# Attention stage of a two-layer block: equal query rows copied on the chip, and one row of softmax sums stored from GpSimd

## The edit

The order of the query parts in the stack becomes 0, 1, 0, 1, 2, 0, so rows 32 to 63 equal rows 0 to 31. GpSimd loads rows 0 to 31 and 64 to 95 from DRAM, and copies rows 0 to 31 onto 32 to 63 in SBUF, 32 x 2048 values, at the end of the fourth unit of each group; the slot is the one that `table_a` opens one unit later. The loads of a slot have three semaphores now, for keys, the upper query rows and the rest. `table_b` waits for keys alone; `table_a` waits for the rest of the queries and for the copy. The context store is five DMAs issued by GpSimd, 16 rows for each of 4 sequences and one for the four rows of sums, in place of one DMA of 128 rows issued by SyncE.

```diff
-        ctx_d = dram("ctx_d", [H, B, 2 * D, S], F32)
+        ctx_d = dram("ctx_d", [H, B, D + 1, S], F32)
...
-        Q_ORDER, K_ORDER = (0, 1, 2, 0, 1, 0), (0, 0, 0, 1, 1, 2)
-        def load_quarter(eng, r, h, half, slot, done):
+        Q_ORDER, K_ORDER = (0, 1, 0, 1, 2, 0), (0, 0, 1, 1, 0, 2)
+        TWICE = 2 * D
+        def load_quarter(eng, r, h, half, slot, k_done, q_top_done, q_rest_done):
...
-            for row in range(r % 2 * STACK // 2, (r % 2 + 1) * STACK // 2):
+            rows, done = (((0, 1, 2), k_done), ((3, 4, 5), k_done), ((0, 1), q_top_done), ((4, 5), q_rest_done))[r]
+            for row in rows:
                 eng.dma_start(stack[row * D:(row + 1) * D, slot], stack_d[ds(h * D, D), order[row], tokens]).then_inc(done, 16)
...
-            GROUP_LOADS = 16 * (2 * STACK + 1)
+            K_LOADS, Q_LOADS = 16 * (STACK + 1), 32
+            CTX_WRITES = 16 * (HB + 1)
...
(SyncE)
-                        ic, wc = ahead(i, w, -2)
-                        if is_unit(ic, wc) and wc % TPB == TPB - 1:
-                            g = wc // TPB
-                            sp.wait_ge(ctx_copied, 4 * ic + g + 1)
-                            apart(sp)
-                            sp.dma_start(ctx_d[ds(2 * ic + g // 2, 1), (g % 2) * HB:(g % 2 + 1) * HB]
-                                         .rearrange("h b m s -> (h b m) s"), ctx_raw[:, g % 2]
-                                         ).then_inc(ctx_written[g % 2], 16)
...
(GpSimd, at the end of a step, after the copies of the end columns)
+                        if w % TPB == TPB - 1 and is_unit(*ahead(i, w, TPB + 1)):
+                            g = w // TPB
+                            wait_count(pool, q_top_loaded[(g + 2) % 4], Q_LOADS * (i + (2 if g == 3 else 1)))
+                            pool.wait_ge(b_ends_copied, BODY * ib + wb + 1)
+                            apart(pool)
+                            pool.tensor_copy(q6[TWICE:2 * TWICE, (g + 2) % 4], q6[0:TWICE, (g + 2) % 4]).then_inc(q_doubled, 1)
+                            pool.wait_ge(q_doubled, 4 * i + g + 3)
+                            apart(pool)
+                        ic, wc = ahead(i, w, -2)
+                        if is_unit(ic, wc) and wc % TPB == TPB - 1:
+                            g = wc // TPB
+                            pool.wait_ge(ctx_copied, 4 * ic + g + 1)
+                            apart(pool)
+                            own = ctx_d[ds(2 * ic + g // 2, 1), (g % 2) * HB:(g % 2 + 1) * HB].rearrange("h b m s -> (h b) m s")
+                            for j in range(HB):
+                                pool.dma_start(own[j, 0:D], ctx_raw[MV * j:MV * j + D, g % 2]).then_inc(ctx_written[g % 2], 16)
+                            pool.dma_start(own[:, D], ctx_raw[D:P:MV, g % 2]).then_inc(ctx_written[g % 2], 16)
...
(TensorE, table_a)
-                            wait_count(pe, group_loaded[g], GROUP_LOADS * (i + (1 if g else 0)))
+                            wait_count(pe, q_rest_loaded[g], Q_LOADS * (i + (1 if g else 0)))
+                            pe.wait_ge(q_doubled, 4 * i + g + 1)
...
(TensorE, table_b)
-                            wait_count(pe, group_loaded[g], GROUP_LOADS * (i + (1 if g else 0)))
+                            wait_count(pe, k_loaded[g], K_LOADS * (i + (1 if g else 0)))
```

More of the change, by code:

```diff
@@ L297, in _ @@
                             for r in range(TPB):
-                                load_quarter(sp, r, 0, 0, 0, first_loaded)
+                                load_quarter(sp, r, 0, 0, 0, first_loaded, first_loaded, first_loaded)
                         if u:
@@ L315, in _ @@
                     sp.wait_ge(far_stored, 16 * 2 * B)
-                    sp.wait_ge(first_loaded, 16 * (2 * STACK + 3))
+                    sp.wait_ge(first_loaded, 16 * (2 * STACK + 1))
                 @block.gpsimd
@@ L616, in build @@
             ctx_raw = sb(st, "ctx_raw", [P, 2, S])
-            group_loaded = [sem(f"group_loaded{s}") for s in range(4)]
+            k_loaded = [sem(f"k_loaded{s}") for s in range(4)]
+            q_top_loaded = [sem(f"q_top_loaded{s}") for s in range(4)]
+            q_rest_loaded = [sem(f"q_rest_loaded{s}") for s in range(4)]
+            q_doubled = sem("q_doubled")
             head_loaded = [sem("head_loaded0"), sem("head_loaded1")]
@@ L720, in step @@
                             sp.dma_start(written(p2c_d, wb), staged(b_stage, wb % 2, wb % TPB)).then_inc(b_written[wb % 2], 16)
-                        ic, wc = ahead(i, w, -2)
-                        if is_unit(ic, wc) and wc % TPB == TPB - 1:
-                            g = wc // TPB
-                            sp.wait_ge(ctx_copied, 4 * ic + g + 1)
-                            apart(sp)
-                            sp.dma_start(ctx_d[ds(2 * ic + g // 2, 1), (g % 2) * HB:(g % 2 + 1) * HB]
-                                         .rearrange("h b m s -> (h b m) s"), ctx_raw[:, g % 2]
-                                         ).then_inc(ctx_written[g % 2], 16)
                         if isinstance(i, int) and BODY * i + w == UNITS - 1:
-                            sp.wait_ge(ctx_written[0], 16 * UNITS // TPB // 2)
+                            sp.wait_ge(ctx_written[0], CTX_WRITES * UNITS // TPB // 2)
                             for u in range(2):
@@ L740, in _ @@
                     for g in range(2):
-                        sp.wait_ge(ctx_written[g], 16 * UNITS // TPB // 2)
+                        sp.wait_ge(ctx_written[g], CTX_WRITES * UNITS // TPB // 2)
                     sp.wait_ge(first_ctx_loaded[1], 16 * 2 * CC)
@@ L777, in step @@
                             for r in ((0, 1), (2,), (3,), ())[w % TPB]:
-                                load_quarter(pool, r, 2 * i + w // 8 + 1, (w // TPB) % 2, slot, group_loaded[slot])
+                                load_quarter(pool, r, 2 * i + w // 8 + 1, (w // TPB) % 2, slot, k_loaded[slot],
+                                             q_top_loaded[slot], q_rest_loaded[slot])
                         if isinstance(i, int) and i < 0 and w >= BODY - TPB:
                             for r in ((0, 1), (2,), (3,), ())[w % TPB]:
-                                load_quarter(pool, r, 0, 1, 1, group_loaded[1])
+                                load_quarter(pool, r, 0, 1, 1, k_loaded[1], q_top_loaded[1], q_rest_loaded[1])
                         if w % 8 == 0 and is_unit(i, w) and is_unit(*ahead(i, w, 8)):
@@ L947, in step @@
                             act.wait_ge(pv_made, BODY * iv + wv + 1)
-                            wait_count(act, ctx_written[g % 2], 16 * (2 * iv + g // 2))
+                            wait_count(act, ctx_written[g % 2], CTX_WRITES * (2 * iv + g // 2))
                             act.copy(ctx_raw[:, g % 2], bank[CTX_BANK][:]).then_inc(ctx_copied, 1)
```

## The computation

```python
scores = jnp.einsum('bhqd,bhkd->bhqk', q, k) / scale
c2p_att = jnp.einsum('bhqd,hpd->bhqp', q, pos_k)
c2p = jnp.take_along_axis(c2p_att, c2p_pos, axis=-1)        # by relative position
p2c_att = jnp.einsum('bhkd,hpd->bhkp', k, pos_k)
p2c = jnp.swapaxes(jnp.take_along_axis(p2c_att, p2c_pos, axis=-1), -1, -2)
scores = scores + (c2p + p2c) / scale
probs = jax.nn.softmax(scores, axis=-1)
ctx = jnp.einsum('bhqk,bhkd->bhqd', probs, v)
...
out = ctx @ Wo + bo + hidden_states
```

## Where the time went without the edit

| | |
|---|---|
| time, median of 3 | 2499.88 us (2490.81 to 2507.68) |
| the profiled execution's own time | 2498.58 us, its span 2497.0 us |
| busy in the whole span | PE 75%, DVE 65%, ACT 40%, POOL 44% |
| busy in 150 to 1150 us | PE 809.55 us, DVE 709.20 us, ACT 603.87 us, POOL 506.35 us |
| DMA share in 150 to 1150 us | 1.03, at 324 GB/s |
| granted TensorE clock in 150 to 1150 us | 0.94 |
| SyncE's queue, waits in that stretch | 89.8 us for written `p2c_d`, 87.5 us for `a_stage`, 33.4 us for `b_stage`, 11.5 us for fills by GpSimd |

### Profiler output for the unedited kernel

The page is one execution under the profiler, slowest core; times in us unless marked ns, Lnnn a source line. Parts: engine busy times, 40 slices in busy tenths (PEclk is TensorE's granted clock), DMA queues, the critical chain, the costliest instruction groups (busy, mean ns, idle before and its releaser), DMA issues. The chain is left out here.

```text
span 2497.0 us, 47233 instructions
## 1 busy us (share of the span) xinstructions
PE 1876.0 (75%) x13556; PEld 1389.2 (56%) x13557; DVE 1626.7 (65%) x3986; ACT 988.5 (40%) x2034; POOL 1092.3 (44%) x1500
## 2 busy tenths in 40 slices
PE   6868887878878888888489997856246059999862
PEld 3436666767666666666357665433136038887531
DVE  8947776777767676777665553477746974444454
ACT  3436665655656565665132332333002013333100
POOL 4125554454545454553122220266750025555576
PEclk9979999998989999999699998877565559999986
DMA  4689999999999999999321100000002154447444
GB/s 156 214 264 344 337 335 332 311 348 288 341 291 348 299 342 295 345 345 304 93 84 59 43 34 1 0 0 1 0 0 71 63 186 153 156 152 143 120 129 122
DMA packets 298261, 465.05 MB, mean 186 GB/s; under 512 B 39404, under 2 KB 230620, under 8 KB 298076
## 3 DMA queue, kind: packets, MB, share of 16 engines
q1 hardware_dynamic: 267612, 392.20, 48.8%
q0 software_dynamic: 30464, 70.45, 10.9%
HBM read 241.11 MB, written 221.38 MB: 185 GB/s over the span
## 5 line engine op out<-in xcount | busy, mean ns | idle before, releaser
L965 DVE CUSTOM_DVE_ANT_0 c2p<-bank,c2p 128x512 f32<-128x512 f32 x512 | 351.3, 686 | 181.0 <-PE bank L861 173.3
L923 ACT ACTIVATE c2p<-c2p,neg_max 128x512 f32<-128x512 f32 x512 | 371.6, 726 | 11.9 <-DVE neg_max L965 11.9
L974 DVE COPY probsT<-bank 128x512 f32<-128x512 f32 x512 | 351.0, 686 | 5.8 <-PE bank L871 5.4
L938 ACT COPY a_stage<-bank 128x320 f32<-128x320 f32 (+1 forms) x512 | 211.0, 412 | 349.9 <-PE bank L830 305.1
L871 PE MATMUL bank<-ident,c2p 128*128 128x128 f32 x2048 | 317.1, 278 | 1.3 <-ACT c2p L923 0.9
L2162 POOL DMA_INDIRECT p_x_tile<-y_d,p_token x160 | 152.3, 952 | 284.3 <-POOLq L1863 163.1
L842 PE MATMUL bank<-tab,k 96*128 96x320 bf16 (+1 forms) x512 | 159.2, 311 | 144.5 <-DVE b_stage L917 74.9
L871 PEld LDWEIGHTS bank<-ident,c2p 128*128 128x128 f32 x2048 | 259.0, 145 | 10.6 <-issue 2.9
L861 PE MATMUL bank<-ident,p2c 128*128 128x128 f32 x1280 | 232.1, 280 | 0.0
L792 POOL COPY end_c2p<-a_stage 128x4 f32<-128x4 f32 (+1 forms) x128 | 24.8, 194 | 393.0 <-ACT a_stage L938 311.3
L917 DVE COPY b_stage<-bank 128x288 f32<-128x288 f32 (+1 forms) x256 | 119.7, 467 | 111.9 <-PE bank L842 55.0
(11 more groups left out here) (270 smaller groups left out, 3946.7 us busy)
## 6 DMA issues: line engine op xcount, KB each, us to landing
p2c_d<-b_stage SPq DMA_DIRECT2D x64, 640.0 KB, 9.1
c2p_d<-a_stage SPq DMA_DIRECT2D x64, 640.0 KB, 7.2
p2c_d<-b_stage SPq DMA_DIRECT2D x64, 576.0 KB, 8.3
c2p_d<-a_stage SPq DMA_DIRECT2D x64, 576.0 KB, 7.1
p2c<-p2c_d SPq DMA_DIRECT2D x256, 144.0 KB, 6.2
c2p<-c2p_d SPq DMA_DIRECT2D x256, 144.0 KB, 6.4
o_sorted_d<-p_o_pair SPq DMA_DIRECT2D x80, 256.0 KB
p_w_all<-in_experts SPq DMA_DIRECT2D x4, 3072.0 KB, 21.4
```

The source lines that it names most:

```text
L923: act.activation(c2p[:, w % 4, j, :], c2p[:, w % 4, j, :], ACT.Exp, bias=neg_max[:, w % 2, j:j + 1], scale=-1.0).then_inc(exp_done, 1)
L938: act.copy(staged(a_stage, wa % 2, wa % TPB)[:, j, :], bank[A_BANK][:, 0:width(wa % TPB)]).then_inc(a_copied, 1)
L965: dve.tensor_tensor_reduce(c2p[:, w % 4, j, :], bank[S_BANKS[(HB * w + j) % 3]][:], c2p[:, w % 4, j, :], -SCALE, LOWEST, ALU.add, ALU.min, ...
L974: dve.tensor_copy(probsT[:, wp % 2, j], bank[T_BANKS[j % 2]][:].rearrange("p (k q) -> p k q", k=TPB)).then_inc(probsT_copied, 1)
```

## Forecast, written ahead of the run

The prediction took DMA traffic to bound the attention stage: 2500 us less 24 for fewer bytes, less 5 for `table_b`'s query waits, plus 10 let through from added work, gave 2481 us, range 2450 to 2528 us.

## Timing with the edit

Run time went up by 1.5%.

The changed kernel takes 2532.45 us, median of 10 runs (2524.88 to 2540.41), against 2492.64 us for the kernel before on the same chip (10 runs). The ratio is 1.0153, with a 95% interval of 1.0129 to 1.0178: slower by about 38 us by the ratio (40 us between the medians). The forecast was 2481 us, 2450 to 2528, and lies on the other side. The profiled execution took 2525.70 us, with a span of 2524.2 us; it is at the quick end of the ten, so the traces differ by 27 us, less than the medians.

The account below looks back on a forecast made before the run.

Parts of the forecast that it names:

- The attention stage is bound by its DMA traffic: Attention stage, 150 to 1150 us: 248 KB less per group at 321 GB/s, 0.76 us a group, gains about 24 us.
- 5 us more by `table_b` freed of query loads: TensorE at `table_b`: its 50.2 us of waits for query loads go, most turning into other waits; 5 us counted.
- The stop of TensorE, 2.4 us per group, mostly hidden: TensorE at `table_a`, once per group, waiting for the query copy: 77 us if nothing hides it; DMA queue hides most.
- The stores, 1.5 us of issue and a wait, let through within 10 us: GpSimd, per group: three more DMA issues and a context-copy wait before the next fills; 10 us shows, TensorE's stop included.
- The strongest way to the other side: TensorE's stop runs the DMA queue dry: half of 77 us shows, plus late fills; about 2520 us; slower by over 1%: 0.25.

## Looking back

### Why the prediction was wrong

**The main cause.** The change puts five store issues, and a wait for the context copy, on GpSimd, in front of work that others wait for. GpSimd takes its instructions in order; once per group the fills of the tables came some 3.8 us later, SyncE could not issue its skewed reads, and it issued no read for 4.5 us where it had been 2.0 us. With one store of 128 rows by SyncE, and all else of the change kept, the ratio to the kernel before was 0.9956 in place of 1.0153. In that kernel a delay of 2.93 us on GpSimd with no DMA at all brought 1.0102. The same five stores, on the same engine, one unit later and those of the last group behind the preparation of the next stage (both moves), brought 0.9993: the two places in GpSimd's order are 0.0160 of the 0.0197 that the stores cost.

**"The attention stage is bound by its DMA traffic", so 24 us are gained, and 5 us more by `table_b` freed of query loads.** This step failed first. It was read from queue shares over 100%. (A group takes 31.3 us by the context copies, and not the 33 us counted ahead, but 248 KB at 321 GB/s are some 25 us over 32 groups either way.) The changed kernel has the same share, 1.04 in place of 1.03 in the stretch 400 to 900 us, at 307 in place of 321 GB/s:

```profile
400.00:900.00 500.00, 412.70 (x4475) 333.24 (x4473) 354.99 (x850) 300.84 (x622) 298.45 (x578) 0.92 1.04 307
```

(us, then busy us of PE, its weight loads, DVE, ACT and POOL, granted clock, DMA share, GB/s). Packets were held longer: 1152-byte packets of the skewed reads took 76.1 ns on average in this stretch, 70.6 before. The Trainium skill says in Perfetto Trace Analysis, Identifying the Most-Contended Engine, that occupancy misleads for the 16 DMA engines and that HBM utilization should be read; this trace agrees, by the two rates at one share. Nor did fewer store bytes show as time: the kernel with both moves has 120 KB less to store per group than the one with the single large store and was no faster (0.9993 against 0.9956). The query part, 128 KB less to load per group and `table_b` without its wait for query loads, gave 11 us with the single store kept, where the forecast had 29 us for both parts. Which of the two brought them wasn't tried, and the trace of that kernel does not show them inside the stage: its score matmuls span 1018.9 us, 1010.5 us before.

**The stop of TensorE, 2.4 us per group, mostly hidden.** This held. The copy took 1.88 us against 2.0 us forecast, and a stop was 2.4 us in most groups. TensorE's waits for the copy sum to 47.2 us, or 61 us with the stops of the same matmul that the view puts under "issue", against 77 us at most. With the single store kept the same stops went with a gain of 11 us, and with the copy one unit earlier the wait was 3.1 us and the ratio 1.0116, not told from 1.0153. With the old loads and their one semaphore the same five stores gave 1.0397, and TensorE waited 131.2 us for query loads ahead of `table_b`: beside delayed stores the query part is worth more.

**The stores, 1.5 us of issue and a wait, let through within 10 us.** This is the term that decided the sign. The forecast counted three more issues per group, gave the wait for the context copy no size, and let the lead of four units and TensorE's free fifth hide most of it. What counted is where the work stands: in front of the fills, five issues were 2.95 us and the wait 0.90 us in the group shown, and the store part as a whole cost 0.0197 of the time, some 49 us. Moving the stores behind the fills, with the end of the stage as late as before, took away 0.0117, some 29 us. The delay with no DMA brought 0.0146, but it also made the next stage late, by about 10 us in the trace. The row that warned of it was in SyncE's waits, 89.8 us for table writes and 11.5 us for fills: SyncE got to its reads with the fills hardly ahead.

**The end of the stage was not in the sum.** Before the change GpSimd had prepared the next stage (two loads, two additions of 2.35 us each) ahead of the last context copy. With the stores in its order it came to this after the copy, and the next stage's first load stood 25.5 us behind the start of that copy, against 17.5 us before and 12.1 us with the single store. With the last stores moved alone the distance was 15.2 us and the ratio 1.0121, whose interval overlaps that of 1.0153; moved on top of the others they took the ratio from 1.0036 (1.0017 to 1.0056) to 0.9993 (0.9968 to 1.0019). So this term is some 8 to 11 us.

**The strongest way to the other side** was given as 2520 us, by TensorE's stop and late fills on top. The measured 2532 us came near that, but the weights were the wrong way round: late fills and the late exit are nearly all of the loss, and the stops of TensorE cost nothing that shows.

What stays open: the 0.0037 between both moves (0.9993) and the single store (0.9956) may be noise or the cost of five issues in place of one; five on SyncE gave 1.0064, with 72.4 us of issue (250 to 1150 us) against 13.6 us. The source of the query part's 11 us is open too. And a delay of the fills has no one price: the query copy puts the fills after each fourth unit back by 2.5 us, and the kernel with it and the single store was faster than the kernel before.

### What to carry to other kernels

Before work is moved to a half-idle engine, look at what comes next in that engine's program and who waits for it; here 3.8 us ahead of a step that feeds the issuing queue, once in each of 32 groups, cost some 29 us in all, and behind the last group, where they stand ahead of the next stage, some 8 to 11 us more. A store that nobody waits for belongs behind the fills and loads of its step, and one large store can be better than five exact ones: here the 120 KB saved per group showed in no time. Give each consumer its own semaphore: with a common one a delay of one producer reached a matmul that had no use for its data (131.2 us of waits).

### What the runs showed of the hardware that was not expected

- A DMA share at or over 1 did not tell the rate, nor that the traffic set the time: it was 1.03 at 321 GB/s and 1.04 at 307 GB/s in the same stage, and 1.04 at 314 GB/s with one large store and a delay on GpSimd (all 400 to 900 us).
- The issue of one 16-row DMA took GpSimd 0.48 us for the stores of 32 KB and 0.49 us for the loads of 64 KB, and 0.59 us for the store of four rows; on SyncE the 16-row stores had a median of 0.41 us but a mean of 0.51 us, the longest 1.20 us. The Trainium skill, DMA: Bandwidth & Descriptors, Issuing engines are not separate DMA queues, says that a second issuing engine only saves sequencer time; the runs agree as far as they go, since the move from SyncE (1.0064) to GpSimd (1.0153) at equal bytes bought nothing.
- TensorE's clock went with the stops. The granted clock fell to the lower of its two levels (1.2 of 2.4 GHz) 23 times between 240 and 1150 us, for 3.4 to 10.2 us each, every time in or right behind a stop of TensorE of some 2 to 7 us, mostly the new one (as at 541, 575, 609, 640, 674 and 705 us). Before the change it fell 18 times there, and the mean over 400 to 900 us was 0.94, against 0.92 after. The kernel with the single store had the same stops, 28 falls and 0.92 as well, and was not slower for it.
